# Values stored unsplit, attention operands loaded in pieces, and a new order of sums, splits and bank copies

## The chip, the cores and the metric

The kernel runs on one NeuronCore of a Trainium2 chip. The time is the device time of one execution in microseconds (us), from the runs shown below; less is better.

Five engines work side by side, each in its own program order: TensorE (PE; its weight loads are shown apart as PEld), VectorE (DVE), ScalarE (ACT), GpSimd (POOL) and SyncE (SP), which here only issues DMAs. They wait for each other by semaphores. An instruction that waits holds everything behind it on its engine.

## What is computed

One transformer layer on x, 32 sequences of 64 tokens of width 512, with a context of the same size:

```python
hidden = concat([context, latents], axis=1)          # latents = layernorm(x)
q = latents @ Wq      # 32 heads of 128
k, v = hidden @ Wk, hidden @ Wv   # 4 key/value heads, 8 query heads each
attn = softmax(q k^T / sqrt(128)) ; out = (attn v) @ Wo
x = x + out
x = x + ffn(layernorm(x))   # blocks of 32 hidden rows, one chosen in each
```

All of it is f32. To reach that precision on PE, a product of two f32 matrices is made of three passes: each operand is split into a high part (a rounded copy, written by ACT) and a low part (the rest, written by DVE or POOL), and `three_passes` (L77 to L79) adds high x high, high x low and low x high.

## The kernel before

There are two stages before the feed-forward part: `Project` (queries, keys and values) and `Attend` (scores, softmax, times V, times Wo). `project_and_attend` writes out the order of both by hand, engine by engine.

**Project.** The token groups e = 0..3 are context tiles 0 and 1, context tiles 2 and 3, and the same for the layer-normed x. Each group first computes 8 value units (v = 0..7, 128 tokens each, 12 matmuls) and then its jobs: one job is a pair of heads and is made of seven block products p1..p7 (Strassen's scheme), six matmuls each. Groups 0 and 1 have 2 jobs each (keys), groups 2 and 3 have 18 (keys and queries), 40 in all. The scheme needs sums of weights (`weight_sums`, POOL, four adds a job) and of tokens (`token_sums`, POOL, four adds a group). ACT and DVE split the results: `high_w1`/`low_w1` and `high_w2`/`low_w2` for the weights of the next job, `high_sums`/`low_sums` for the token sums. ACT also copies product banks out (`copy_p1`, `copy_u2`, `copy_u3`, `copy_c21`), and DVE adds to the copies (`add_c11`, `add_c12`, `add_c22`). The plain tokens are split by `plain_high_act` and, from group 1 on, by `plain_low_pool`.

A value unit ends in a bank. `high_v` (ACT, L525) and `low_v` (DVE, L608) split it into `vo`, two buffers deep, and `store_v` (SP, L413) sends both parts to `v_d` in HBM as two DMAs in runs of 128 elements (512 bytes). The PE's `values` waits for `v_low` of the unit two before it. In the program of SP, all 8 `store_v` of a group stand ahead of the next weights (`load_w`) and of the next group's context (`load_context`).

**Attend.** 16 steps (4 tiles x 4 key/value heads) of 8 slots (one sequence each). A slot has 4 score matmuls (shown as 8 records, L932), 4 transposes (L944), one times-V of 3 matmuls and 12 matmuls with Wo. ACT does, per slot, four exponentials (L846), the high part of the transposed probabilities (L856), of one Wo row block (`high_wo`, L863) and of the output (`high_o`, L837); DVE the maxima, the probabilities (L899) and the low parts; POOL the low part of Wo (`low_wo`, L826). Wo comes in row blocks of 256 KB, one a slot, `load_wo` (L802), into two raw buffers and a ring of three split ones.

The queries, keys and values of a step come from HBM by `load_step(u)`: one DMA of 2 MB for the queries, one of 512 KB for the keys, two of 512 KB for the values, already split. In the slot loop it is called for step u+1 at slot 1 of step u, in one piece, ahead of the Wo loads of the later slots.

The first 8 slots run inside the last four jobs of Project, two in each (`MIXED = JOBS - TB // 2`). Step 0 is loaded at job 34, step 1 in the last job, 39. Its query buffer lies over the raw weights, so the load waits for `w_low2` of all jobs, and its key buffer lies over split weights, so that load waits for `p3` of job 38.

## Time and profile before

| | us |
|---|---|
| median of 3 runs | 1615.98 |
| lowest and highest | 1606.6, 1617.26 |
| the profiled execution | 1612.23 |
| its span, first to last instruction | 1610.50 |
| mean granted PE clock over the span | 0.971 of full |

The stages in the trace: Project to about 485 us, the mixed jobs to about 565 us, Attend to about 1205 us, and the feed-forward part to the end. A waiting PE costs time directly wherever PE is the engine that the others follow. The granted clock matters beside it: the clock is granted at one of two levels, 2.4 GHz or half of it. After some pauses of PE the lower one is granted for a few microseconds, and a matmul of 128x512 then takes 0.63 us in the timeline in place of 0.39.

### The profile page before, as it was taken

To read this page: it belongs to the slowest core of one execution; us is meant where nothing else is said; L and a number is where in the kernel's file an instruction comes from. 1 tells how busy PE (TensorE), PEld (TensorE's weight loads), DVE (VectorE), ACT (ScalarE), POOL (GpSimd) and SP (SyncE) were. 2 spreads that over 40 slices of the span, in tenths; PEclk is the share of its full clock that TensorE was granted. 3 is DMA by queue.
4 is the path that set the end of the run, shared out by engine and by line. 5 is a ranking of instruction groups with operands and counts; after the bars stand their busy time and mean duration, and the time that the engine had idled before them with its cause. 6 is when DMAs were issued, how large, how long until landed. Compare 5 with 4: busy or idle time off the path is not lost. (4 is left out here: it accounts for less than half of the span.)

```text
span 1610.5 us, 21824 instructions
## 1 busy us (share of the span) xinstructions
PE 1504.1 (93%) x7384; PEld 1231.1 (76%) x7384; DVE 867.7 (54%) x1599; ACT 751.4 (47%) x1978; POOL 420.1 (26%) x367
## 2 busy tenths in 40 slices
PE   5889999999999689999999999999998999999999
PEld 4677888778887567887788778777876878787776
DVE  5654744434446345665566655555664465564644
ACT  4453455434445346665566555555662441323222
POOL 4543434705432012222222222222242510000000
PEclk8999999999999799999999999999999999999999
DMA  7566544464464455545454545334623212001010
GB/s 227 152 170 180 187 164 160 153 175 160 168 207 149 143 164 162 153 144 164 144 171 144 164 137 169 119 117 125 211 89 107 102 40 79 1 27 53 27 40 26
DMA packets 104667, 212.31 MB, mean 132 GB/s; under 512 B 7408, under 2 KB 40176, under 8 KB 103280
## 3 DMA queue, kind: packets, MB, share of 16 engines
q1 hardware_dynamic: 103408, 205.68, 40.1%
q10 hardware_dynamic: 1152, 5.24, 0.9%
q8 instruction: 62, 1.02, 0.3%
q14 instruction: 45, 0.37, 0.1%
HBM read 143.79 MB, written 67.11 MB: 131 GB/s over the span
## 5 line engine op out<-in xcount | busy, mean ns | idle before, releaser
L826 POOL TENSOR_TENSOR at_wo_s<-at_wo_raw,at_wo_s 128x512 fp32r<-128x512 f32 x128 | 163.8, 1280 | 549.3 <-ACT at_wo_s L863 549.3
L846 ACT ACTIVATE at_e<-bank,at_negmax 128x128 f32<-128x128 f32 x512 | 181.0, 366 | 193.1 <-DVE at_negmax L886 193.0
L77 PE MATMUL bank<-at_wo_s,at_o 128*128 128x512 f32 x512 | 225.8, 441 | 3.1 <-DVE at_o L878 2.9
L79 PE MATMUL bank<-at_wo_s,at_o 128*128 128x512 f32 x512 | 204.9, 400 | 0.0
L78 PE MATMUL bank<-at_wo_s,at_o 128*128 128x512 f32 x512 | 203.9, 398 | 0.0
L932 PEld LDWEIGHTS bank<-at_k,at_q 128*128 128x128 f32 x1024 | 138.2, 199 | 48.1 <-ACT at_e L846 24.8
L77 PE MATMUL bank<-pr_odd,pr_wop 128*128 128x512 f32 x400 | 161.8, 404 | 13.7 <-ACT pr_qo L506 13.7
L932 PE MATMUL bank<-at_k,at_q 128*128 128x128 f32 x1024 | 143.9, 286 | 28.9 <-ACT at_e L846 14.6
L587 DVE SCALAR_TENSOR_TENSOR pr_qo<-bank,pr_qo 128x512 f32<-128x512 f32 x120 | 82.5, 689 | 160.5 <-ACT pr_qo L506 112.7
L878 DVE TENSOR_TENSOR at_o<-bank,at_o 128x512 fp32r<-128x512 f32 x128 | 88.4, 691 | 138.5 <-ACT at_o L837 138.5
L506 ACT ACTIVATE pr_qo<-bank 128x512 f32<-128x512 f32 x160 | 94.8, 595 | 144.6 <-PE bank L79 143.0
L79 PE MATMUL bank<-pr_odd,pr_wop 128*128 128x512 f32 x400 | 158.2, 395 | 0.0
L78 PE MATMUL bank<-pr_odd,pr_wop 128*128 128x512 f32 x400 | 157.8, 394 | 0.0
L863 ACT ACTIVATE at_wo_s<-at_wo_raw 128x512 fp32r<-128x512 f32 x128 | 82.4, 645 | 77.6 <-DMA at_wo_raw<-wo 68.5
L79 PEld LDWEIGHTS bank<-at_wo_s,at_o 128*128 128x128 f32 x512 | 98.2, 192 | 22.7
L899 DVE TENSOR_TENSOR at_prob<-at_e,at_inverse 128x256 f32<-128x256 f32 x256 | 109.2, 426 | 8.7
L897 DVE RECIPROCAL at_inverse<-at_total 128x2 f32<-128x2 f32 x256 | 42.4, 165 | 129.6 <-ACT at_e L846 112.5
L77 PEld LDWEIGHTS bank<-at_wo_s,at_o 128*128 128x128 f32 x512 | 99.4, 194 | 16.0 <-issue 3.7
L78 PEld LDWEIGHTS bank<-at_wo_s,at_o 128*128 128x128 f32 x512 | 99.6, 194 | 12.6
L846 ACT ACTIVATION_READ_ACCUMULATOR at_e<-bank,at_negmax 128x1 f32 x512 | 103.9, 203 | 0.0
L77 PEld LDWEIGHTS bank<-pr_odd,pr_wop 128*128 128x128 f32 x400 | 76.5, 191 | 30.8 <-issue 10.6
L886 DVE TENSOR_REDUCE at_negmax<-bank 128x4 f32<-128x512 f32 x128 | 87.1, 681 | 14.5 <-PE bank L932 14.5
(163 smaller groups left out, 3177.6 us busy)
## 6 DMA issues: line engine op xcount, KB each, us to landing
q_d<-pr_qo SPq DMA_DIRECT2D x64, 512.0 KB, 2.6
at_q<-q_d SPq DMA_DIRECT2D x16, 2048.0 KB, 8.3
at_wo_raw<-wo SPq DMA_DIRECT2D x128, 256.0 KB, 2.7
pr_wraw<-w_pairs SPq DMA_DIRECT2D x40, 512.0 KB, 3.4
v_d<-pr_vo SPq DMA_DIRECT2D x64, 256.0 KB, 3.6
at_v<-v_d SPq DMA_DIRECT2D x32, 512.0 KB, 11.0
k_d<-pr_qo SPq DMA_DIRECT2D x16, 512.0 KB, 3.4
at_k<-k_d SPq DMA_DIRECT2D x16, 512.0 KB, 10.5
```

Source lines behind the costliest of these rows:

```text
L77: nc.tensor.matmul(out, sh, mh, start=start, stop=False, skip_group_check=read_between)
L78: nc.tensor.matmul(out, sh, ml, start=False, stop=False, skip_group_check=read_between)
L79: return nc.tensor.matmul(out, sl, mh, start=False, stop=stop, skip_group_check=read_between)
L506: self.nc.scalar.activation(self.qo_part(job, head, tile), self.of_bank(job, self.bank_a(job)), ACT.Copy, scale=SCALE if self.is_key(job) ...
L587: self.nc.vector.scalar_tensor_tensor(part, of, SCALE if self.is_key(job) else 1.0, part, ALU.mult, ALU.add).then_inc(added, 1)
L826: self.nc.gpsimd.tensor_tensor(to[:, 1], self.wo_raw[:, number % 2], to[:, 0], ALU.subtract).then_inc(self.wo_low, 1)
L846: last = self.nc.scalar.activation(self.e[:, i], self.s_ps[:, i * KEYS:(i + 1) * KEYS], ACT.Exp, bias=self.negmax[:, i:i + 1], accum_out=s ...
L863: self.nc.scalar.activation(self.wo_s[:, number % self.WO_RING, 0], self.wo_raw[:, number % 2], ACT.Copy).then_inc(self.wo_high, 1)
L878: self.nc.vector.tensor_tensor(part[:, 1], self.o_ps[:].rearrange("p (h t) -> p h t", h=HG), part[:, 0], ALU.subtract).then_inc(self.o_low, 1)
L886: self.nc.vector.tensor_reduce(self.negmax[:], self.s_ps[:].rearrange("p (i k) -> p i k", i=4), AXIS.X, ALU.max, negate=True).then_inc(sel ...
L899: self.nc.vector.tensor_tensor(self.prob[:, rows], self.e[:, rows], self.inverse[:, rows].unsqueeze(2).to_broadcast([P, 2, KEYS]), ALU.mul ...
L932: last = self.nc.tensor.matmul(self.s_ps[:, i * KEYS:(i + 1) * KEYS].rearrange("p (k t) -> p k t", k=2), self.q[u % 2][:, i, j], self.k[u ...
```

## The change

Five edits.

1. Value units are copied out by ACT alone (`copy_v`), as f32, into one of four buffers, and stored by one DMA in runs of 512 elements. They are split when a step loads them: 512 KB in two DMAs, in runs of 128 elements, into `v_raw` (one buffer for all steps from 1 on), then `high_v` (ACT) and `low_v` (POOL), two halves each, in slots 6 and 7 of the step before.
2. `load_step` becomes `load_q` (four pieces of 512 KB, slots 0 to 3) and `load_k`, `load_v` (slot 4). Step 0's pieces are spread over jobs 26 to 31. Step 1's queries are loaded in job 38, its keys and values in job 39.
3. The mixed jobs are 35 to 38 in place of 36 to 39. The last job carries only the scores, exponentials and probabilities of slot 8. Wo's first two row blocks are loaded in job 37.
4. In the value phase of a group, `high_sums`/`low_sums` come after units 4, 5, 6 (before: 1, 2, 3). The first job's weight splits come after unit 3, and POOL does `token_sums(0)` ahead of `weight_sums(1)`.
5. In a job, ACT copies `p1` and `c21` (and the output `high_o`) before it splits the next weights; DVE does `add_c12` before `low_w1`; POOL does the next weight sums before the plain splits of the next group.

The core of the diff:

```diff
     def store_v(self, sp, e, v):
-        sp.wait_ge(self.v_low, number + 1)
-        for half in range(2):
-            to = self.v_d[self.KIND[e], T, :, :, :, 2 * m + half].rearrange("s g t d -> t (s g) d")
...
+        sp.wait_ge(self.v_copied, number + 1)
+        sp.dma_start(self.v_d[self.KIND[e], T, m], self.vo[:, number % self.V_OUT]
+                     ).then_inc(self.v_stored[number % self.V_OUT], 16)
...
+    def copy_v(self, act, e, v):
         number = 8 * e + v
         act.wait_ge(self.v_done, number + 1)
+        wait(act, self.v_stored[number % self.V_OUT], 16 * (number // self.V_OUT))
+        self.nc.scalar.activation(self.vo[:, number % self.V_OUT], self.bank_v(e, v)[:], ACT.Copy).then_inc(self.v_copied, 1)
...
     def values(self, pe, e, v):
-            pe.wait_ge(self.v_low, 8 * e + v - 1)
+            pe.wait_ge(self.v_copied, 8 * e + v - 1)
...
+    def load_q(self, sp, u, pair):
...
         elif u == 1:
             sp.wait_ge(pr.w_low2, pr.ALL_JOBS)
         else:
             sp.wait_ge(self.s_done, TB * (u - 1))
+        job = pr.FIRST_JOB[2 + T // 2] + 2 + HG // 2 * g + pair
+        sp.wait_ge(pr.q_stored[job % 2], 32 * (job // 2 + 1))
+        sp.dma_start(self.q[u % 2][:, pair].rearrange("p b t -> p (b t)"),
+                     self.q_d[T, g, pair]).then_inc(self.q_loaded[u % 2], 16)
+    def load_k(self, sp, u):
...
         if u == 1:
             sp.wait_ge(pr.p_done[3], pr.ALL_JOBS - 1)
...
+    def load_v(self, sp, u):
...
+        wait(sp, self.v_low, 2 * u)
         for kind in range(2):
+            sp.dma_start(self.v_raw[min(u, 1)][kind * L:(kind + 1) * L],
+                         self.v_d[kind, T, :, :, g * DH:(g + 1) * DH].rearrange("m (h t) d -> t (m h) d", h=2)
+                         ).then_inc(self.v_loaded, 16)
...
+    def low_v(self, pool, u, half):
+        pool.wait_ge(self.v_high, 2 * u + half + 1)
...
+    def high_v(self, act, u, half):
+        act.wait_ge(self.v_loaded, 32 * (u + 1))
+        if u == 1:
+            act.wait_ge(self.project.p_done[3], self.project.ALL_JOBS)
+        wait(act, self.pv_done, TB * (u - 1))
...
     def times_v(self, pe, k):
         if j == 0:
-            pe.wait_ge(self.v_loaded[u % 2], 32 * (u // 2 + 1))
+            pe.wait_ge(self.v_low, 2 * (u + 1))
...
-        MIXED = JOBS - TB // 2
+        MIXED = JOBS - 1 - TB // 2
...
@@ SP, slot loop
-                if j == 1:
-                    at.load_step(sp, u + 1)
+                if j in range(HG // 2):
+                    at.load_q(sp, u + 1, j)
+                if j == HG // 2:
+                    at.load_k(sp, u + 1)
+                    at.load_v(sp, u + 1)
...
@@ SP, jobs
-                    if job == MIXED - 2:
-                        at.load_step(sp, 0)
-                    if job == JOBS - 1:
+                    part = job - MIXED + 9
+                    if part in range(4):
+                        at.load_q(sp, 0, part)
...
+                    if job == JOBS - 3:
                         for number in range(2):
                             at.load_wo(sp, number)
-                        at.load_step(sp, 1)
+                    if job == JOBS - 2:
+                        for pair in range(HG // 2):
+                            at.load_q(sp, 1, pair)
+                    if job == JOBS - 1:
+                        at.load_k(sp, 1)
+                        at.load_v(sp, 1)
...
@@ ACT, value units and jobs
-                    if v in (1, 2, 3):
-                        pr.high_sums(act, e, v - 1)
+                    if v == 3 and e == 0:
+                        pr.high_w1(act, 0)
+                        pr.high_w2(act, 0)
+                    if v in (4, 5, 6):
+                        pr.high_sums(act, e, v - 4)
...
-                    pr.high_w1(act, job + 1)
                     pr.copy_p1(act, job)
                     if pending(job) is not None:
                         pr.copy_c21(act, job - 1)
                     if k is not None:
                         at.high_o(act, k - 2)
+                    pr.high_w1(act, job + 1)
+                    pr.high_w2(act, job + 1)
+                    if k is not None:
                         at.exponentials(act, k + 1)
-                    pr.high_w2(act, job + 1)
...
@@ ACT and POOL, slot loop
+                if j >= TB - 2:
+                    at.high_v(act, u + 1, j - TB + 2)
...
+                if u > 0 and j >= TB - 2:
+                    at.low_v(pool, u + 1, j - TB + 2)
...
@@ PE, last job
                     pr.p6(pe, job)
-                    if k is not None:
+                    if k is not None and k + 2 < TB:
                         at.scores(pe, k + 2)
+                    if job == JOBS - 1:
+                        at.scores(pe, TB)
```

## Rows read from the trace of the kernel before

**Rows 1.** The page, part 1: busy time, share, instructions of each engine.

```profile
PE 1504.1 (93%) x7384; PEld 1231.1 (76%) x7384; DVE 867.7 (54%) x1599; ACT 751.4 (47%) x1978; POOL 420.1 (26%) x367
```

**Rows 2.** Waits of PE, whole span: releaser, us in total, times, longest.

```profile
PE bank L77 <- DVE at_o L878: 28.5, 15, 5.5
PE bank L77 <- DVE pr_vo L608: 16.4, 6, 10.6
...
PE bank L77 <- DVE pr_wv_s L537: 6.8, 1, 6.8
```

**Rows 3.** Stretches of PE: from:to, length, busy (count), granted clock, DMA share, GB/s.

```profile
0.00:160.00 160.00, 126.56 (x523) 0.93 0.63 181
160.00:480.00 320.00, 315.73 (x1404) 1.00 0.48 172
480.00:535.00 55.00, 52.43 (x266) 0.97 0.42 131
535.00:570.00 35.00, 20.75 (x97) 0.76 0.61 193
570.00:1200.00 630.00, 591.56 (x3193) 0.97 0.48 148
1200.00:1610.00 410.00, 397.12 (x1908) 0.99 0.15 51
```

**Rows 4.** Instructions on the tile pr_wraw: DVE's first weight split, ns min/median/max.

```profile
L574 DVE TENSOR_TENSOR pr_wop<-pr_wraw,pr_wop x40: 1491/1522/3192, 18.3 to 518.9; 128x1280 fp32r<-128x1280 f32 x40
```

**Rows 5.** Timeline of SP, ACT, PE, head: start, length, engine, line, operation.

```profile
47.59 2.43 SPq L374 DMA_DIRECT2D pr_xf<-ctxT  x4
...
53.60 1.29 ACT L463 ACTIVATE pr_odd<-pr_xf 128x512 fp32r<-128x512 f32 x2 [5.98 <-DMA pr_xf<-ctxT]
...
55.52 0.77 PE L77 MATMUL bank<-pr_odd,pr_wop 128*128 128x512 f32 x1 [5.27 <-ACT pr_qo L506]
```

**Rows 6.** Timeline of ACT in group 2: a weight split held by POOL.

```profile
301.50 1.27 ACT L492 ACTIVATE pr_wop<-pr_wraw 128x1280 fp32r<-128x1280 f32 x1 [4.67 <-POOL pr_wraw L428]
```

**Rows 7.** Timeline of SP and PE where attention step 1 starts.

```profile
538.71 0.43 SPq L783 DMA_DIRECT2D at_q<-q_d  x1
...
554.28 2.05 PE L932 MATMUL bank<-at_k,at_q 128*128 128x128 f32 x8 [14.25 <-issue]
```

**Rows 8.** Timeline of SP in attention: query loads of steps 3 and 15.

```profile
613.40 0.38 SPq L783 DMA_DIRECT2D at_q<-q_d  x1
...
1125.03 0.38 SPq L783 DMA_DIRECT2D at_q<-q_d  x1
```

**Rows 9.** Timeline of PE in attention: scores of two slots in a row.

```profile
698.15 1.05 PE L932 MATMUL bank<-at_k,at_q 128*128 128x128 f32 x8
...
702.94 1.05 PE L932 MATMUL bank<-at_k,at_q 128*128 128x128 f32 x8
```

**Rows 10.** Timeline of ACT over a stalled slot.

```profile
737.42 0.37 ACT L846 ACTIVATE at_e<-bank,at_negmax 128x128 f32<-128x128 f32 x1 [2.94 <-DVE at_negmax L886]
...
741.78 0.37 ACT L846 ACTIVATE at_e<-bank,at_negmax 128x128 f32<-128x128 f32 x1 [1.36 <-DVE at_negmax L886]
...
753.44 0.63 ACT L863 ACTIVATE at_wo_s<-at_wo_raw 128x512 fp32r<-128x512 f32 x1 [5.32 <-DMA at_wo_raw<-wo]
```

**Rows 11.** Instructions on the tile at_wo_raw: count, duration min/median/max in ns; landing.

```profile
L863 ACT ACTIVATE at_wo_s<-at_wo_raw x128: 622/649/653, 560.3 to 1224.2; 128x512 fp32r<-128x512 f32 x128
L826 POOL TENSOR_TENSOR at_wo_s<-at_wo_raw,at_wo_s x128: 1262/1277/1343, 561.0 to 1224.9; 128x512 fp32r<-128x512 f32 x128
...
DMA to landing us min/median/max: 2.4/2.7/14.7
```

**Rows 12.** DMA issues: count, KB each, median us to landing.

```profile
at_q<-q_d SPq DMA_DIRECT2D x16, 2048.0 KB, 8.3
...
v_d<-pr_vo SPq DMA_DIRECT2D x64, 256.0 KB, 3.6
at_v<-v_d SPq DMA_DIRECT2D x32, 512.0 KB, 11.0
```

More of the change, by code:

```diff
@@ L312, in __init__ @@
         self.v_done = n.sem("v_done")
-        self.v_high = n.sem("v_high")
-        self.v_low = n.sem("v_low")
-        self.v_stored = [n.sem(f"v_stored{i}") for i in range(2)]
+        self.v_copied = n.sem("v_copied")
+        self.v_stored = [n.sem(f"v_stored{i}") for i in range(self.V_OUT)]
     def group_of(self, job):
@@ L744, in __init__ @@
         self.k_loaded = [n.sem(f"k_loaded{i}") for i in range(2)]
-        self.v_loaded = [n.sem(f"v_loaded{i}") for i in range(2)]
+        self.v_loaded = n.sem("v_loaded")
+        self.v_high = n.sem("v_high")
+        self.v_low = n.sem("v_low")
         self.wo_loaded = [n.sem(f"wo_loaded{i}") for i in range(2)]
@@ L864, in high_wo @@
                                   ACT.Copy).then_inc(self.wo_high, 1)
+    def high_v(self, act, u, half):
+        if u >= self.STEPS:
+            return
+        act.wait_ge(self.v_loaded, 32 * (u + 1))
+        if u == 1:
+            act.wait_ge(self.project.p_done[3], self.project.ALL_JOBS)
+        wait(act, self.pv_done, TB * (u - 1))
+        part = slice(half * TB // 2, (half + 1) * TB // 2)
+        self.nc.scalar.activation(self.v[u % 2][:, 0, part], self.v_raw[min(u, 1)][:, part], ACT.Copy).then_inc(self.v_high, 1)
     def store_x1(self, act, T):
@@ L1060, in _ @@
             set_identity(nc, pool, shared.ident, shared.ident_set, shared.ident_done)
-            for job in range(2):
-                pr.weight_sums(pool, job)
+            pr.weight_sums(pool, 0)
             pr.token_sums(pool, 0)
+            pr.weight_sums(pool, 1)
             for e in GROUP_LIST:
@@ L1075, in _ @@
                         pr.token_sums(pool, e + 1)
+                    if job == MIXED - 2:
+                        for half in range(2):
+                            at.low_v(pool, 0, half)
             for k in range(TB - at.WO_AHEAD, SLOTS + TB):
+                u, j = k // TB, k % TB
                 at.low_wo(pool, k - TB + at.WO_AHEAD)
+                if k == TB:
+                    for half in range(2):
+                        at.low_v(pool, 1, half)
+                if u > 0 and j >= TB - 2:
+                    at.low_v(pool, u + 1, j - TB + 2)
                 part = k - TB * at.DRAIN
@@ L1140, in _ @@
                         at.high_wo(act, k + 1 - TB + at.WO_AHEAD)
+                    if job == JOBS - 1:
+                        at.exponentials(act, TB)
                     pr.copy_u3(act, job)
+                    if job == MIXED - 2:
+                        for half in range(2):
+                            at.high_v(act, 0, half)
                     if job == MIXED - 1:
@@ L1151, in _ @@
                 at.high_wo(act, k - TB + at.WO_AHEAD)
+                if k == TB:
+                    for half in range(2):
+                        at.high_v(act, 1, half)
+                if j >= TB - 2:
+                    at.high_v(act, u + 1, j - TB + 2)
                 if u % GROUPS == 1 and u > 1 and j == 1:
@@ L1199, in _ @@
                     k = first_slot(job)
-                    pr.low_w1(dve, job + 1)
                     if k is not None:
@@ L1205, in _ @@
                         pr.add_c12(dve, job - 1)
+                    pr.low_w1(dve, job + 1)
                     if k is not None:
@@ L1222, in _ @@
                         pr.normalize(dve, 0 if job == 1 else 1 + at_job // 2)
+                    if job == JOBS - 1:
+                        at.maximum(dve, TB)
+                        at.probabilities(dve, TB)
                     pr.add_c22(dve, job)
```

87 lines of the change are left out of this document (40 added, 47 removed).

## The prediction

> **What bounds the kernel now.** I read the page's busy times first. PE is busy 93% of the span, no other engine over 54% (its weight loads, which overlap, aside) [rows 1]. The change leaves PE's matmuls as they are, so it can only win back time in which PE stands still or runs at half clock. The second view, stretches of PE, says where that is [rows 3]. The reader is to see three numbers in each row: length, busy time, granted clock. The idle time is 33.4 us in 0 to 160, 4.3 in 160 to 480, 2.6 in 480 to 535, 14.3 in 535 to 570 and 38.4 in 570 to 1200. The last row, the feed-forward part with 12.9 us idle, has no edited line in it. The third view, PE's waits, names the releasers: DVE's value split L608 (16.4 us) and DVE's output split L878 (28.5 us) [rows 2]. DVE is only the last link there, as the timelines show.
>
> *Head.* PE's first matmul waits 6.8 us for loads and splits [rows 2]; nothing in the change touches that. The wait of 10.6 us is for a value split. In program order DVE stands in `low_sums`, which waits for POOL's token sums, and ACT waits for one of only two `vo` buffers. Then SP, held in 16 stores, issues the next context at 47.59; ACT can split it at 53.60, after 5.98 us of waiting, and the `copy_u2` behind it lets PE go on at 55.52, after 5.27 us [rows 5].
>
> *Group 2.* ACT stands 4.67 us before a weight split that waits for POOL [rows 6], and `copy_p1` stands behind it.
>
> *Transition.* The load of step 1's queries is issued at 538.71 and PE's scores start at 554.28, after 14.25 us of nothing [rows 7].
>
> *Attention.* Two scores in a row are 4.79 us apart [rows 9], so an undisturbed step of 8 slots takes 38.3 us. The query loads of steps 3 and 15, 12 steps apart, are 511.6 us apart [rows 8], 42.6 us a step: 4.3 us are lost in each, 51.8 us in the twelve. The mechanism is in the timeline of ACT: it waits 5.32 us for a Wo block [rows 10]. Such a block lands in 2.7 us as a rule and in 14.7 at worst [rows 11], because it queues behind 3.5 MB of `load_step`, whose 2 MB of queries alone take 8.3 us [rows 12]. ACT works in order, so output split, maxima and exponentials all slip, and PE stops.
>
> **The change part by part.** First what there is to win. In 0 to 160: 33.4 - 6.8 = 26.6 us idle, and a clock of 0.93 over 160 us hides at most 11.2 us more. Part of that falls on idle time, so I take 7 of it (bounds 0 and 11.2): 33.6. In 160 to 480: 4.3. In 480 to 535: 2.6 + 0.03 x 55 = 4.2. In 535 to 570: 14.3 idle, and 0.24 x 35 = 8.4 at most for the clock, mostly under the stall itself; with 2.5 of it 16.8. In 570 to 1200: 38.4 + 0.03 x 630 = 57.3, which agrees with 51.8 for twelve of the steps. Sum: 116.2 us. Now what remains, or is new.
>
> *Values unsplit (edit 1).* 32 DVE splits and half the bytes of the stores go. With 4 buffers and one DMA of 256 KB a unit (3.6 us to land [rows 12], a unit taking 12 x 0.225 = 2.7 us, from 315.73 us for 1404 matmuls [rows 3]) no copy waits for a store. So the 10.6 us go whole. What is late next is the context for group 1: unit 7 ends, ACT copies it and splits the last sum (about 0.6 + 1.3, after the 128x512 copy of 0.65 [rows 11]), SP issues, and 6.0 us pass to the split (53.60 - 47.59 [rows 5]), then about 1.3 for the split and `copy_u2`: 9.2 us. PE meanwhile has p1, p2, p6, p5, 24 x 0.225 = 5.4 us. Remaining wait 3.8, and 1.7 for the clock after it (bounds 0 and 8, since the stores ahead of it are now half as many bytes). I leave 3.4 more for `add_c22` behind the layer norm and other small waits of the head (bounds 0 and 8).
>
> *Added splits.* Each step gets two ACT copies of 0.65 and two POOL subtractions of 1.28 [rows 11]. POOL is busy 26% [rows 1], and its work stands behind `low_wo`. ACT's loop (exponentials to exponentials) takes 741.78 - 737.42 = 4.36 us when it is not held [rows 10], 0.43 less than the slot. With a copy it takes about 4.36 + 0.65 = 5.0, 0.2 over, in slots 6 and 7 alone, and it gains 0.43 in each of the six others; the exponentials of slot k+1 have the rest of slot k before the next scores. Price 0; if that lead is gone, 2 x 0.2 x 14 = 6 us. POOL's work can also lengthen DVE's. The first weight split on DVE takes 1.52 us as a rule and 3.19 at worst, with POOL's adds beside it [rows 4]. In attention only the probabilities have both inputs in SBUF, and POOL now works 2.56 us in a row in two slots; I price it at 0, because `low_wo` starts after the probabilities are done. Each collision at its worst, the length of one POOL operation, would be 2 x 1.28 x 14 = 36 us: a rival below.
> The Trainium skill (SBUF — State Buffer, section "SBUF: two separate sides") has the rule behind this: an operation of DVE with two SBUF inputs and one of GpSimd exclude each other for the whole instruction. The 3.19 us above agree with it.
>
> *Loads in pieces (edit 2).* Slots 0 to 3 move 256 + 512 KB each, which at 2.7 us for 256 KB and 8.3 for 2 MB [rows 11, 12] is over before the next Wo load 4.79 us later. Slot 4 moves keys and values, 1 MB, of it 512 KB in short runs. Bound from above: the two value DMAs at 3.6 each, the price of a value store in the same runs [rows 12], the keys at 2 x 2.7 for two Wo blocks [rows 11]: 12.6 us if nothing overlaps. The next Wo block would then wait 12.6 - 4.8 = 7.8 and land after 10.5. It is issued about a slot and a half before ACT needs it, 7.2 us, so ACT would wait 3.3 us. Bound from below: the 3.5 MB burst cost 14.7 in all, so 1 MB costs 4.2, and nothing waits. I take 0, the lower bound, because the burst's row is the one of such loads side by side; the upper bound is a rival. What stays in attention I put at 2 us, the three places where DVE adds x between the tiles.
> The Trainium skill (DMA: Bandwidth & Descriptors, section "Rules for kernel authors") speaks against this edit: 1 MiB or more per DMA for the best bandwidth, and coalesce. Its own table has 341 GB/s at 1 MB. By the rule the pieces of 512 KB take a little longer in all than the 2 MB; the trace shows 8.3 us for 2 MB and no query load of 512 KB. The sum would not change, as there is time between the pieces.
>
> *Transition (edits 2 and 3).* A mixed job takes 42 x 0.225 + 2 x (4.79 - 12 x 0.225) = 13.6 us. Step 1's queries wait for `w_low2` in job 38, about half a job before job 39, so their 8.3 us are over when slot 8's scores come. The keys wait for p3 of job 38, inside job 39: after it an add and the issue, about 0.65 + 0.43 [rows 7, 11], then 2.7 to 5.4 to land (one or two Wo blocks), against p2 and p6, 12 x 0.225 = 2.7 us, on PE. Wait 1.1 to 3.8, I take 2.5, and 1.3 for clock. Step 1's values are split in slot 8: on POOL 1.28 + 2.56 and on ACT 0.65 after the Wo block, against one slot of 4.79 with the block landing late in it; 1.2 (bounds 0 and 2.6). Left: 5 us.
>
> *Order (edits 3 to 5).* The bank copies no longer stand behind a late weight split, so the 4.3 us of 160 to 480 go, and the 4.2 of 480 to 535 too, as step 0's load comes in pieces. The exponentials now come behind both weight splits; the price is 1 us over four jobs (bounds 0 and 4: 0.65 and 1.3 a job at worst half hidden).
>
> Sum: 116.2 - (3.8 + 1.7 + 3.4) - 2 - 5 - 1 = 99.3 us off. The span becomes 1610.5 - 99.3 = 1511.2, the profiled execution 1.73 more, 1512.9. The median of the runs lies 3.75 above the profiled one; I give 1514.
>
> **Rivals.** (a) The burst of keys and values still holds a Wo block. For it: half of its bytes are in runs of 512 bytes. Against it: 1 MB in place of 3.5. By the upper bound ACT waits 3.3 us a step, PE a part of it, say 2 x 14 = 28 us: 1542. (b) The head or the transition stays held, by the context's load or the keys: most of 33.6 stays in the worst case, half in a likely one, 17 us: 1531. (c) POOL's V splits hold DVE in every step, up to 36 us, with half of it 18: 1532. (d) Slower than before. The one mechanism: ACT, in order, waits in `high_v` for values that land after slot 6. It has three slots, 14.4 us, plus most of one. Values took 11.0 us behind 2.5 MB [rows 12]; now they have 512 KB before them. It decides when the landing passes 18 us, and to lose it all must pass by 99.3 / 14 = 7 us more, 25 us: then 1612 and up. (e) The loss in attention is not the burst, but the slot itself, and a step stays at 42.6 us: 1514 + 55 = 1569. Against it: between stalls 4.79 is exact, and the wait on ACT names the Wo block.
>
> **How the numbers follow.** Forecast 0.70; (a) 0.09; (b) 0.09; (c) 0.05; (e) 0.03; (d) 0.02; 0.02 for a gain within 1%, by several of them. The forecast's own range: all bounds to the good side give 13 us less, 1501, and a little clock; 1498. To hold 8 in 10, and the milder half of (a) and (b), the upper end is 1540. A change of 1% is about what a measurement of this kernel can tell. Faster by more: all but (d) and the last, 0.96; within 1% 0.02; slower 0.02.
>
> **What would show it.** Right: `at_wo_raw` lands in at most 8 us in all steps; query loads of steps 12 apart are 460 to 470 us apart; PE's wait before the scores of slot 8 is under 4 us; no wait on a value split in the head; granted clock 1.00 from 620 to 1190. Wrong: a wait of ACT for `at_wo_raw` or `at_v_raw` in each step (a, d); DVE's probabilities clearly longer where POOL splits V (c); slots over 4.85 us without a wait (e).

## The result, and the profile after

The changed kernel takes 1502.5 us (median of 4 runs, 1499.5 to 1509.7). The kernel before, run on the same chip, takes 1611.3 (1597.7 to 1617.3). The ratio is 0.934, 95% interval 0.927 to 0.942. The forecast was 1514, with a range of 1498 to 1540, and the measured median lies inside it. The profiled execution took 1504.1 us, of which 1502.4 are the span, against 1612.2 and 1610.5 before: 108.1 us less, where 99.3 were forecast.

Part 1 of the page, after, answers to [rows 1].

```profile
PE 1469.1 (98%) x7384; PEld 1215.0 (81%) x7384; DVE 838.2 (56%) x1567; ACT 765.6 (51%) x2010; POOL 448.0 (30%) x399
```

PE has the same 7384 matmuls. It stands still for 1502.4 - 1469.1 = 33.3 us in place of 106.4, so 73.1 of the 108.1 us are idle time won. The other 35.0 are busy time that became shorter, for the most part by a higher granted clock.

The stretches of PE after (length, busy time and count, granted clock, DMA share, GB/s) answer to [rows 3]. The work has moved under them: the last scores of attention start at 1085.9 in place of 1193.9.

```profile
0.00:160.00 160.00, 147.94 (x652) 1.00 0.52 181
160.00:480.00 320.00, 320.00 (x1466) 1.00 0.45 165
480.00:535.00 55.00, 48.50 (x242) 0.97 0.51 175
535.00:570.00 35.00, 35.00 (x198) 1.00 0.46 146
570.00:1200.00 630.00, 621.13 (x3388) 0.99 0.43 141
1200.00:1502.00 302.00, 296.55 (x1449) 1.00 0.10 35
```

The 160 to 480 stretch has no gap left. In 570 to 1200 PE is idle for 8.9 us, but 620 to 1040, nearly eleven steps, has only 0.9 of it. The other 8.0 lie behind 1040, at the end of attention and the start of the feed-forward part (4.8 us before the output splits, 2.9 in the sequencer). The kernel before has the same waits, 5.3 and 2.8 us, between 1140 and 1310. The one stretch at a lower clock ahead of 570 is 480 to 535, where both remaining waits of the transition lie.

The longest waits of PE after (releaser, us in total, times, longest) answer to [rows 2].

```profile
PE bank L77 <- DVE pr_wv_s L534: 6.8, 1, 6.8
PE bank L77 <- DVE at_o L899: 4.8, 2, 2.9
PE bank L953 <- issue: 3.9, 1, 3.9
PE ff_m L1695 <- PEq L1002: 2.9, 1, 2.9
PE bank L77 <- POOL at_wo_s L828: 2.6, 1, 2.6
...
PE bank L77 <- DVE pr_qo L584: 1.8, 1, 1.8
PE bank L77 <- ACT pr_qo L503: 1.5, 1, 1.5
```

DVE's output split had 28.5 us in 15 waits and has 4.8 in 2. No wait of PE on a value split or value copy is left. The first wait, 6.8 us, is the untouched one.

Landing of the Wo blocks after, from the instructions on the tile at_wo_raw; it answers to [rows 11].

```profile
DMA to landing us min/median/max: 2.4/2.6/5.8
```

SP's value loads of attention steps 3 and 15 (start, length, operation, count) show the pace that [rows 8] showed before.

```profile
571.99 1.26 SPq L795 DMA_DIRECT2D at_v_raw<-v_d  x2
...
1033.96 1.26 SPq L795 DMA_DIRECT2D at_v_raw<-v_d  x2
```

(1033.96 - 571.99) / 12 = 38.5 us a step in place of 42.6, with 38.3 for eight undisturbed slots. From step 3 on, loads of keys, one a step, lie 38.2 to 38.3 us apart, and 39.1 at three places, the ones between tiles.

### The profile page after: what moved, and what is told of

It reads as the page before. It is cut to its first block and busy times, and to the rows that moved or that the text cites. A ratio compares the mean times of both kernels' runs of the same rounds, so it can differ in the third digit from the quotient of the medians.

```text
span 1502.4 us, 21949 instructions
## 1 busy us (share of the span) xinstructions
PE 1469.1 (98%) x7384; PEld 1215.0 (81%) x7384; DVE 838.2 (56%) x1567; ACT 765.6 (51%) x2010; POOL 448.0 (30%) x399
## 5 line engine op out<-in xcount | busy, mean ns | idle before, releaser
L77 PE MATMUL bank<-at_wo_s,at_o 128*128 128x512 f32 x512 | 222.0, 434 | 5.6 <-DVE at_o L899 2.9
L79 PE MATMUL bank<-at_wo_s,at_o 128*128 128x512 f32 x512 | 202.4, 395 | 0.0
L78 PE MATMUL bank<-at_wo_s,at_o 128*128 128x512 f32 x512 | 200.9, 392 | 0.0
L77 PE MATMUL bank<-pr_odd,pr_wop 128*128 128x512 f32 x400 | 159.4, 399 | 2.4 <-ACT pr_qo L503 1.5
L79 PE MATMUL bank<-pr_odd,pr_wop 128*128 128x512 f32 x400 | 156.2, 391 | 0.0
L78 PE MATMUL bank<-pr_odd,pr_wop 128*128 128x512 f32 x400 | 156.1, 390 | 0.0
L953 PEld LDWEIGHTS bank<-at_k,at_q 128*128 128x128 f32 x1024 | 134.1, 192 | 17.5 <-issue 4.3
L953 PE MATMUL bank<-at_k,at_q 128*128 128x128 f32 x1024 | 136.1, 276 | 5.1 <-issue 3.9
L79 PEld LDWEIGHTS bank<-at_wo_s,at_o 128*128 128x128 f32 x512 | 96.3, 188 | 21.9
L77 PEld LDWEIGHTS bank<-at_wo_s,at_o 128*128 128x128 f32 x512 | 97.2, 190 | 18.2 <-issue 3.3
L78 PEld LDWEIGHTS bank<-at_wo_s,at_o 128*128 128x128 f32 x512 | 97.5, 191 | 12.4
L420 POOL TENSOR_TENSOR pr_wraw<-pr_wraw 128x256 f32<-128x256 f32 x40 | 34.6, 866 | 214.6 <-DMA pr_wraw<-w_pairs 214.6
L1589 ACT ACTIVATE ff_hidden<-ff_h 128x512 f32<-128x512 f32 x56 | 33.5, 598 | 122.5 <-PE ff_h L79 122.5
L1636 DVE SCALAR_TENSOR_TENSOR ff_hidden<-ff_m,ff_hidden 128x512 f32<-128x512 f32 x56 | 38.7, 691 | 99.5 <-PE ff_m L1709 99.5
```

What stands on the lines that cost most here:

```text
L77: nc.tensor.matmul(out, sh, mh, start=start, stop=False, skip_group_check=read_between)
L78: nc.tensor.matmul(out, sh, ml, start=False, stop=False, skip_group_check=read_between)
L79: return nc.tensor.matmul(out, sl, mh, start=False, stop=stop, skip_group_check=read_between)
L953: last = self.nc.tensor.matmul(self.s_ps[:, i * KEYS:(i + 1) * KEYS].rearrange("p (k t) -> p k t", k=2), self.q[u % 2][:, i, j], self.k[u ...
L1636: nc.vector.scalar_tensor_tensor(hidden[:, i], m_ps[1][:], 0.0, hidden[:, i], ALU.max, ALU.mult).then_inc(used_done, 1)
```

## The experiments

Medians in us, with the lowest and highest run in brackets. Ratios are to the kernel before, run beside each group on the same chip (1604.3 for a1 to a4, 1609.7 for b1 to b4, 1610.0 for c1 to d3). The changed kernel was not run again in these groups. Differences below are to its 1502.5 from another chip; where they are small, a4 and b4, which behave like it, are the better comparison within their groups.

| run | edit | median | ratio, 95% interval |
|---|---|---|---|
| a1 | before, loads in pieces | 1542.8 (1540.2 to 1546.7) | 0.961 (0.956 to 0.966) |
| a2 | after, a step's loads at once | 1526.7 (1518.8 to 1535.9) | 0.951 (0.944 to 0.958) |
| a3 | after, edit 4 undone | 1520.2 (1516.1 to 1520.6) | 0.946 (0.941 to 0.952) |
| a4 | after, two value buffers | 1502.8 (1501.0 to 1505.8) | 0.936 (0.932 to 0.941) |
| b1 | after, edit 5 undone | 1509.4 (1507.4 to 1513.0) | 0.940 (0.937 to 0.944) |
| b2 | after, last job mended | 1497.6 (1493.4 to 1505.5) | 0.934 (0.930 to 0.938) |
| b3 | after, one more ACT copy a slot | 1529.6 (1527.9 to 1536.8) | 0.953 (0.950 to 0.957) |
| b4 | after, queries at once | 1503.8 (1501.3 to 1515.2) | 0.938 (0.934 to 0.943) |
| c1 | before, edit 4 alone | 1595.9 (1592.8 to 1604.5) | 0.993 (0.990 to 0.996) |
| d1 | after, value stores doubled | 1507.4 (1501.0 to 1515.1) | 0.937 (0.934 to 0.940) |
| d2 | before, edits 2, 4 and 5 | 1542.7 (1537.9 to 1544.8) | 0.958 (0.956 to 0.961) |
| d3 | after, queries and keys at once | 1508.1 (1500.3 to 1512.1) | 0.937 (0.934 to 0.940) |

**The burst in attention.** The theory: 3.5 MB issued at once hold a Wo block back, and all engines slip behind ACT. The rival (e): the slot itself is too long. a1 is the kernel before with nothing but this taken away.

```
-                if j == 1:
-                    at.load_step(sp, u + 1)
+                if j <= HG // 2:
+                    at.load_piece(sp, u + 1, j)   # j 0..3: 512 KB of queries; 4: keys, values
```

> The kernel before with one edit: in the slot loop, the step load comes in pieces (queries 512 KB in each of slots 0 to 3, keys and values, still 1 MB of split values, in slot 4). All else as before. If the burst behind the Wo blocks is what costs attention its 4.3 us a step: about 50 to 55 us off, 1611 to about 1558, query loads of steps 3 and 15 then 12 x 38.4 = 461 us apart, and Wo blocks land in under 8 us. If the loss lies in the slot itself or in the splits' order: about 1611, and still 512 us apart. The 14 us wait before slot 8 and the waits of the head stay in both cases.

Measured: 1542.8, 61.5 us off, where 50 to 55 were expected; that counted 12 steps, and 14 loads of 4.3 us each make 60. Steps take 38.5 us on average (38.3, and 39.0 between tiles), and a block lands in 7.6 us at worst. a2 is the opposite edit on the changed kernel: slot 1 issues all of the next step.

```
-                if j in range(HG // 2):
-                    at.load_q(sp, u + 1, j)
-                if j == HG // 2:
+                if j == 1:
+                    for pair in range(HG // 2):
+                        at.load_q(sp, u + 1, pair)
```

> The changed kernel with one edit undone: all four query pieces, the keys and the values of a step are issued together at slot 1 again (3 MB). If the burst is the cause: 3 MB last about 12 us, Wo blocks land in about 12, ACT waits 3 to 5 us a step, and 35 to 50 us come back, to about 1545. If the pieces brought nothing: 1503.

Measured: 1526.7, only 24 more, where 35 to 50 were expected. The waits of ACT for Wo blocks, over the whole span (us in total, times, longest), go with the burst: before, a1, a2.

```profile
ACT at_wo_s L863 <- DMA at_wo_raw<-wo: 68.5, 17, 7.9
```

```profile
ACT at_wo_s L880 <- DMA at_wo_raw<-wo: 5.0, 3, 3.3
```

```profile
ACT at_wo_s L873 <- DMA at_wo_raw<-wo: 39.0, 16, 4.0
```

In a2 the burst is 3.0 MB, as the values have half their bytes. Two query loads that are 11 steps apart show what is lost.

```profile
607.12 2.04 SPq L775 DMA_DIRECT2D at_q<-q_d  x4
...
1048.98 1.82 SPq L775 DMA_DIRECT2D at_q<-q_d  x4
```

That is 40.2 us a step, 1.7 more than in the changed kernel, against 4.1 for 3.5 MB. The loss does not go with the bytes, so it has a limit somewhere. b4 and d3 look for it, with 2.0 and 2.5 MB issued in slot 1 and the rest in slot 4.

```
+                if j == 1:
+                    for pair in range(HG // 2):
+                        at.load_q(sp, u + 1, pair)
+                    at.load_k(sp, u + 1)          # d3 only
                 if j == HG // 2:
-                    at.load_k(sp, u + 1)          # d3 only
                     at.load_v(sp, u + 1)
```

> The changed kernel with the four query pieces of a step (2 MB) issued together in slot 1, and keys and values still in slot 4. 3.5 MB at once made a Wo block land after 14.7 us and cost 4.3 us a step, 3.0 MB 11.3 us and 1.8 a step. If the loss begins only when a Wo block lands later than its lead of about 7 us, 2 MB (8.3 us for the queries) lands it at 6 to 8: 0 to 0.3 us a step, 1502 to 1507. Rival, that the loss goes with the bytes at once: (2.0 of 3.0 MB) x 1.8 = 1.2 a step, 1502.5 + 17 = 1519.

> The changed kernel with a step's queries and keys (2.5 MB) issued in slot 1 and only the values in slot 4. Measured so far: 2.0 MB at once, a Wo block lands after 6.9 us at worst and nothing is lost; 3.0 MB, 11.3 us and 1.8 us a step; 3.5 MB, 14.7 and 4.3. The landing grows by 4.4 to 6.8 us per MB, so 2.5 MB lands the block after about 9.1; the loss runs 0.74 us for each us of landing and is zero at 8.9. A limit there: at most 0.3 us a step, 1502 to 1507. Rival, a limit at 7 us, just above what 2.0 MB showed: 2.1 x 0.74 x 14 = 22 us, or by the straight line from there to 11.3 about 0.9 a step, 1515.

Measured: 1503.8 and 1508.1. The second median would speak for a loss, but its traced execution (1501.1 us) shows none: steps of 38.5 us, and the same waits of ACT for Wo blocks as in the changed kernel (5.1 us in 3; 5.9 in 3 there). The spread between its runs may have another place, treated below. The worst landing of a Wo block is read between 555 and 1050 us, where attention runs alone; the loss of a step is taken against the changed kernel's 38.5 us:

| issued at once | kernel | worst landing, us | loss a step, us |
|---|---|---|---|
| 1.0 MB | after | 4.6 | 0 |
| 1.5 MB | a1 | 7.6 | 0 |
| 2.0 MB | b4 | 6.4 | 0 |
| 2.5 MB | d3 | 7.3 | 0 |
| 3.0 MB | a2 | 11.3 | 1.7 |
| 3.5 MB | before | 14.7 | 4.1 |

For these loads the limit lies between 2.5 and 3.0 MB. What the last 0.5 MB adds are the values, in runs of 512 bytes, so the bytes and the kind of load are not told apart. The prediction gave a Wo block a lead of 7.2 us. Measured on one block of the changed kernel (timelines of SP and ACT), it is 655.34 - 647.78 = 7.56 us from the issue to ACT's split:

```profile
647.78 0.33 SPq L804 DMA_DIRECT2D at_wo_raw<-wo  x1
...
655.34 0.65 ACT L873 ACTIVATE at_wo_s<-at_wo_raw 128x512 fp32r<-128x512 f32 x1
```

Landings of up to 7.3 us fit into that, and 11.3 do not. So it was not needed to spread the queries over four slots: to take the keys and values, or the values alone, three slots away was enough. b4 and d3 still load the queries in four DMAs of 512 KB; one of 2 MB beside them was not run. The Trainium skill (DMA: Bandwidth & Descriptors, section "Rules for kernel authors") asks for 1 MiB or more per DMA. Here a load of 512 KB lands in 3.6 us as a rule (median in the changed kernel), four make 14.4 in turn against 8.3 for one of 2 MB [rows 12], and that has no price, since each has a slot of 4.8 us to itself. The rule is one of bandwidth, and what held this stage was the landing of a small load.

**The lead of ACT.** The prediction put the added value copies at 0, since ACT's loop takes 4.36 us against a slot of 4.79. b3 adds a copy to every slot.

```
         wait(act, self.pv_done, k - 1)
+        if k >= TB:
+            self.nc.scalar.activation(self.spare[:], self.pT_ps[:], ACT.Copy)
```

> The changed kernel with one more 128x512 copy on ACT in every slot of the attention from slot 8 on (about 0.6 us; its result is not used). The prediction held that ACT's loop has 4.36 us of work against a slot of 4.79, so that copies in two of eight slots cost nothing. If that is the size of the lead: the loop becomes 4.95, 0.16 over, in slots 0 to 5, and more in 6 and 7, where the value copies stand: 0.16 x 6 + 0.8 x 2 = 2.6 us a step, 14 steps: about 36 us more, 1539. Rival, that part of the 4.36 was waiting and the lead is longer (ACT is busy 51% of the span): slots stay at 4.79, time 1502 to 1510.

Measured: 1529.6, 27 more, where 36 were expected: the loop becomes 4.85 us, not 4.95. Its length of 4.36 is the size that was read. The start of the exponentials in five slots of b3, the third left out (timeline of ACT):

```profile
660.30 0.37 ACT L857 ACTIVATE at_e<-bank,at_negmax 128x128 f32<-128x128 f32 x1 [1.36 <-DVE at_negmax L910]
...
665.15 0.37 ACT L857 ACTIVATE at_e<-bank,at_negmax 128x128 f32<-128x128 f32 x1 [1.36 <-DVE at_negmax L910]
...
674.83 0.37 ACT L857 ACTIVATE at_e<-bank,at_negmax 128x128 f32<-128x128 f32 x1 [1.36 <-DVE at_negmax L910]
...
680.19 0.37 ACT L857 ACTIVATE at_e<-bank,at_negmax 128x128 f32<-128x128 f32 x1 [1.35 <-DVE at_negmax L910]
```

660.30 to 665.15 is 4.85, that is 4.36 + 0.49: a copy of 0.61 us adds 0.49, since the next instruction starts before it ends (in this trace the copy starts at 661.69 and the one behind it at 662.16). In a slot with a value copy too it is 680.19 - 674.83 = 5.36, and PE waits. The same view of the changed kernel, through both slots with a value copy:

```profile
624.73 0.37 ACT L856 ACTIVATE at_e<-bank,at_negmax 128x128 f32<-128x128 f32 x1 [1.35 <-DVE at_negmax L907]
...
629.61 0.37 ACT L856 ACTIVATE at_e<-bank,at_negmax 128x128 f32<-128x128 f32 x1 [1.36 <-DVE at_negmax L907]
...
634.48 0.37 ACT L856 ACTIVATE at_e<-bank,at_negmax 128x128 f32<-128x128 f32 x1 [1.36 <-DVE at_negmax L907]
...
639.10 0.37 ACT L856 ACTIVATE at_e<-bank,at_negmax 128x128 f32<-128x128 f32 x1 [1.35 <-DVE at_negmax L907]
```

4.88 and 4.87 us: ACT falls back by 0.09 and 0.08, twice, and makes it good in the next slot (4.62). The value copies overrun their slots by less than a tenth of a microsecond, and cost nothing.

**The head.** The prediction gave the 10.6 us before a value split to the old storing, two buffers and a split ahead of each store. Two runs on the changed kernel tell this apart from the order of the token sums.

```
     V_OUT = 4                                  # a4: 2
```

> The changed kernel with two value buffers in place of four. If the one DMA of 2.0 us is what freed the copies, two buffers are enough, since units are 2.7 us apart: within 2 us of 1503. If four buffers were needed: waits of ACT for the stores in each value phase and 5 to 10 us more.

```
             pr.weight_sums(pool, 0)            # a3
-            pr.token_sums(pool, 0)
             pr.weight_sums(pool, 1)
+            pr.token_sums(pool, 0)
```

(In a3, ACT's and DVE's first weight splits and sum splits also go back to their earlier places.)

> The changed kernel with edit 4 undone (token sums split after units 1, 2, 3, first job's weight splits ahead of the units, POOL's sums in the old order). The prediction put the 10.6 us wait of the head down to the value splits and their two buffers, so by it at most 3 us come back: 1503 to 1506. Rival: the wait was ACT and DVE standing in the token sums for POOL. Then PE waits about 8 us after unit 5 again and runs at half clock after it: 1511 to 1514.

Measured: 1502.8 and 1520.2. a3 lies beyond both of its expectations. Two buffers cost nothing (ACT waits once for a store, 2.3 us, PE never); the old order costs 17.6 us, 17.4 against a4 on the same chip. Some 5 of them are a wait of another kind, the third row below, which has its own paragraph at the end of this section. The long waits of PE come back in a3 though nothing is split before a store (timeline of PE, three waits of the head):

```profile
32.60 0.77 PE L77 MATMUL bank<-pr_wv_s,pr_even 128*128 128x512 f32 x1 [6.83 <-ACT pr_vo L522]
48.77 0.47 PE L77 MATMUL bank<-pr_odd,pr_wop 128*128 128x512 f32 x1 [3.49 <-ACT pr_qo L503]
...
73.00 0.76 PE L77 MATMUL bank<-pr_even,pr_wop 128*128 128x512 f32 x1 [7.11 <-DVE pr_qo L584]
```

This looks as if edit 4 alone had been it. c1 puts that to the proof on the kernel before, and d1 gives the changed kernel the old bytes of its value stores.

```
+            pr.token_sums(pool, 0)             # c1: before, with edit 4 alone
             pr.weight_sums(pool, 1)
-            pr.token_sums(pool, 0)
```

> The kernel before (1611.3 us) with edit 4 alone: POOL's token sums ahead of the second job's weight sums, and the first weight splits and the splits of the sums later in the value phase of ACT and DVE. Undone in the changed kernel this edit cost 17.6 us. If it is worth that by itself: 1592 to 1596, and no wait of 10 us for a value split in the head. Rival, the prediction's attribution, that this wait came from the value splits and the two buffers of the old storing, so that the new order needs edit 1: 1603 to 1611, with the 10.6 us still there.

```
+        sp.dma_start(self.v_x[self.KIND[e], T, m], self.vo[:, number % self.V_OUT]   # d1
+                     ).then_inc(self.v_stored[number % self.V_OUT], 16)
```

> The changed kernel (1502.5 us) with every value unit stored a second time, to a scratch area that nothing reads: the bytes and the count of value stores as before, without the DVE splits. It prices the halved stores of edit 1. If the copies never wait for a store, since four buffers cover it, and the loads of the context don't queue behind them: 1502 to 1504. Rival, that the context of group 1 comes later behind twice the stores (the prediction's bound was 8 us): 1506 to 1511, with a longer wait of PE for the bank copy near 39 us.

c1: 1595.9, 14 us off, within 1.0% of the kernel before. The time is that of the first expectation, but the wait did not go: its 10.6 us became 7.2. The timelines of PE and ACT in c1 say what holds now:

```profile
31.81 0.77 PE L77 MATMUL bank<-pr_wv_s,pr_even 128*128 128x512 f32 x1 [7.20 <-DVE pr_vo L608]
51.46 0.77 PE L77 MATMUL bank<-pr_odd,pr_wop 128*128 128x512 f32 x1 [5.18 <-ACT pr_qo L506]
...
23.92 0.60 ACT L525 ACTIVATE pr_vo<-bank 128x512 fp32r<-128x512 f32 x1 [5.47 <-DMA v_d<-pr_vo]
```

ACT waits 5.47 us for a store to free a buffer. In a3 the same wait of PE stands behind the sums (ACT waits for POOL there: 5.00 us before the split of the first sum). So there were two causes, each of which covers the other: the sums of POOL, and the stores. With one gone, PE waits some 7 us for the other. Only with both gone is the wait gone. Which part of the old storing it takes is open in part. d1 has double bytes but four buffers and no split, a4 has two buffers but half the bytes, and in neither does PE wait for a value copy; so neither is enough alone. DVE's split between copy and store was not tried alone, nor was any pair of the three.

**Edit 5.** b1 puts the weight splits back around the bank copies, and POOL's first piece ahead of its weight sums.

```
+                    pr.high_w1(act, job + 1)
                     pr.copy_p1(act, job)
...
-                    pr.high_w1(act, job + 1)
-                    pr.high_w2(act, job + 1)
                     if k is not None:
                         at.exponentials(act, k + 1)
+                    pr.high_w2(act, job + 1)
```

> The changed kernel (1502.5 us) with the old order inside a job: weight splits of ACT and DVE around the bank copies, and POOL's first piece before the weight sums. The prediction gave this edit 4.3 us in 160 to 480 and a part of 4.2 in 480 to 535, less 1 for the later exponentials. If that holds: 1508 to 1511, ACT again some 4.7 us before a weight split that waits for POOL in group 2, and about 4 us idle on PE there. Rival, that this wait of group 2 also came from the token sums' old order and its late stores: 1502 to 1504, no wait of that kind.

Measured: 1509.4, 6.9 more, and 5.5 more than b4 on the same chip; the intervals of the two overlap, so the waits carry this reading. ACT's wait of [rows 6] is back to the hundredth, and there is a second place that the prediction did not name, in the head (timelines of ACT and PE in b1):

```profile
36.12 1.27 ACT L489 ACTIVATE pr_wop<-pr_wraw 128x1280 fp32r<-128x1280 f32 x1 [3.95 <-POOL pr_wraw L425]
...
277.16 1.27 ACT L489 ACTIVATE pr_wop<-pr_wraw 128x1280 fp32r<-128x1280 f32 x1 [4.67 <-POOL pr_wraw L425]
...
38.02 0.76 PE L77 MATMUL bank<-pr_odd,pr_wop 128*128 128x512 f32 x1 [5.08 <-ACT pr_qo L503]
```

The 5.08 us of PE stand against 1.49 in the changed kernel: 3.6 us more; 160 to 480 has 2.4 us idle in place of none.

**The transition.** b2 takes the two waits that are left between jobs 38 and 39 and attention step 1.

```
+            for number in (2, 3):
+                at.load_wo(sp, number)
             for tile in range(2):
                 pr.store_job(sp, JOBS - 1, tile)
...
-                    if job == JOBS - 1:
-                        at.scores(pe, TB)
                     pr.p5(pe, job)
...
+                    if job == JOBS - 1:
+                        at.scores(pe, TB)     # after p7; p4 and p3 ahead of scores(TB + 1)
```

(ACT and DVE also copy and add their last banks ahead of the exponentials and maxima of slot 8.)

> The changed kernel with three moves in the last job: Wo blocks 2 and 3 are loaded ahead of job 39's store, the scores of slot 8 come after p7 with p4 and p3 ahead of those of slot 9, and ACT and DVE copy and add their last banks ahead of the work of slot 8. If the changed kernel's 3.86 us before the scores of slot 8, the 2.64 us of POOL before Wo block 2 (a part of it on PE) and the half clock after them are what they seem: 4 to 7 us less, 1496 to 1499, and a clock of 1.00 throughout 480 to 620. Rival, that the wait only moves, to p4 or to the drain of the projection's banks: 1501 to 1504, with a new wait of PE at p4, p3 or the scores of slot 9.

Measured: 1497.6, and 6.2 less than b4 on the same chip. In its trace PE waits once between 480 and 570, for 1.18 us before the scores, and 535 is reached with 53.8 us busy of 55 in place of 48.5. The span of the profiled execution is 1495.5, 6.9 less. This is the fastest of all versions run, though its interval and that of the changed kernel overlap. What the two waits were, from the timelines of PE and SP of the changed kernel:

```profile
505.93 1.99 PE L953 MATMUL bank<-at_k,at_q 128*128 128x128 f32 x8 [3.86 <-issue]
524.43 0.47 PE L77 MATMUL bank<-at_wo_s,at_o 128*128 128x512 f32 x1 [2.64 <-POOL at_wo_s L828]
...
514.51 1.82 SPq L403 DMA_DIRECT2D q_d<-pr_qo  x2
516.38 0.42 SPq L804 DMA_DIRECT2D at_wo_raw<-wo  x1
```

The first is the load of the keys, issued at 500.55, 5.4 us before PE goes on. The second is Wo block 2, which SP can't issue before the last job's store at 514.51. Its transfer is slow besides: it lands in 5.0 us, not 2.6, and ACT splits it at 521.45 after waiting 2.25 us for it. An issue some 2.6 us earlier or a landing in the usual time would each have about sufficed; b2, which issues the block at 503.07, doesn't tell them apart.

**All but edits 1 and 3.** d2 is a1 with edits 4 and 5 added. The first two steps' loads stay as they were, too.

> The kernel before (1611.3 us) with edits 2, 4 and 5, but the values still split before the store and the first two steps' loads and the mixed jobs as they were. By the single prices (pieces alone 61.5 us in an earlier run, edits 4 and 5 undone in the changed kernel 17.6 and 6.9): 1611 - 86 = 1525, so that edits 1 and 3 together are worth 22. If edit 1 were needed for the head: 1535 to 1543, the value of the pieces alone. If edit 1 were worth nothing beside the others, what is left is the wait before the scores of slot 8 (11.4 in place of 3.9 us) and its clock: 1510 to 1515.

Measured: 1542.7. By their ratios, 0.958 and 0.961, it can't be told from a1, so edits 4 and 5 brought nothing clear here without edit 1, though edit 4 alone brought some 14 us in c1. PE's idle time in 0 to 160 is 31.9 us in d2, 32.4 in a1 and 27.1 in c1. A part of this is seen in d2's waits: PE waits 6.84 us for a value split, as in c1, and 6.97 us at a place where a1 waits 1.37 and c1 1.36. That place needs a paragraph of its own. The rest, from d2 to the changed kernel, some 35 to 40 us, belongs to edits 1 and 3 and the early loads of edit 2 together (PE still waits 12.2 us before slot 8 in d2); neither edit 1 nor edit 3 was run alone.

**A wait that depends on a phase.** While it normalizes a token tile in the head, DVE runs four operations of one kind. Their time, all four together, in four kernels (timeline of DVE; the changed kernel first, where the second row is the next tile, then b1, b3 and d1):

```profile
50.43 5.14 DVE L563 TENSOR_SCALAR pr_x_in<-pr_x_in,pr_meanvar,pr_rstd 128x512 f32<-128x512 f32 x4
...
66.99 1.92 DVE L563 TENSOR_SCALAR pr_x_in<-pr_x_in,pr_meanvar,pr_rstd 128x512 f32<-128x512 f32 x4
```

```profile
55.45 4.10 DVE L563 TENSOR_SCALAR pr_x_in<-pr_x_in,pr_meanvar,pr_rstd 128x512 f32<-128x512 f32 x4
```

```profile
53.32 7.88 DVE L563 TENSOR_SCALAR pr_x_in<-pr_x_in,pr_meanvar,pr_rstd 128x512 f32<-128x512 f32 x4
```

```profile
54.44 8.95 DVE L565 TENSOR_SCALAR pr_x_in<-pr_x_in,pr_meanvar,pr_rstd 128x512 f32<-128x512 f32 x4
```

POOL, in d1, beside the last row:

```profile
50.27 5.36 POOL L436 TENSOR_TENSOR pr_odd<-pr_xf,pr_odd 128x512 fp32r<-128x512 f32 x4
55.59 2.56 POOL L443 TENSOR_TENSOR pr_xf<-pr_xf 128x1024 f32<-128x1024 f32 x1
58.29 2.34 POOL L446 TENSOR_TENSOR pr_xf<-pr_xf 128x1024 f32<-128x1024 f32 x1
60.70 2.40 POOL L448 TENSOR_TENSOR pr_xf<-pr_xf 128x1024 f32<-128x1024 f32 x1
```

1.92 us with POOL idle. Beside POOL's short operations (four in 5.4 us) it is 5.14. Where DVE comes 4 us later, it meets the long ones, of 2.4 us each, waits about one of them for each of its own, and needs 8.95. What counts is where POOL stands, not the time: b1 comes later still, at 55.45, but there POOL has operations of 0.7 to 0.9 us at that moment, and it takes 4.10. The bank add behind it is late, and PE waits 7.07 us in place of 1.76. Of the fourteen traces the duration is 4.09 or 4.10 in four (before, a1, b1, c1), 5.13 to 5.15 in five, 7.88 in one, and 8.94 or 8.95 in four (a2, a3, d1, d2) with a wait of PE of 7.0 us. The Trainium skill (SBUF — State Buffer, section "SBUF: two separate sides") says that a DVE operation in a two-port mode, or with two SBUF inputs, and one of GpSimd exclude each other for the whole instruction. Which mode this one runs in no row shows; its times agree with the rule, and add that the price depends on which of POOL's operations is met. This wait also marks how far the head has come: PE is past it at 75.05 before, 56.31 after, 73.00 in a3, 70.94 in c1, 64.13 in d1 and 77.16 in d2.

It may account for a part of the spread inside the kernels, too: the changed one has 1499.5 and 1509.7, b4 1501.3 and 1515.2, d3 1500.3 and 1512.1. Where the traced run of such a kernel had the long wait (a2, b3, d1), it was among the longest of its kernel. But c1, without it in the traced run (4.09), spreads from 1592.8 to 1604.5, and that run was the longest; the kernel before (4.10) spreads by 20 us. That the other long runs had it is argued, not shown. For d1 and d3 it means that a median of 5 us above the changed kernel's is not yet a cost of their edits: both have runs at 1501 and below. Whether doubled stores make the long wait more frequent stays open.

## Why the prediction came out as it did

**Attention, 57.3 us to win, 2 left.** Held. Steps of 38.5 us; 620 to 1040 has 0.9 us idle at a granted clock of 1.00. The sign "1.00 from 620 to 1190" did not quite come: it is 0.99, and 0.93 in 1100 to 1150, since that stretch now takes in the start of the feed-forward part. The mechanism, a Wo block behind a burst, was shown by a1 and a2 from both sides. The 2 us for the places between tiles stand as three steps of 39.1 us beside 38.3, 0.8 each, 2.4 in all. Rival (e) falls with a1. What the prediction had not seen is the limit. a2, with the values halved and all at once, loses 1.7 us a step in place of 4.1, so a good part of this gain would probably have come with edit 1 alone; a2 also cuts the queries into four DMAs, and edit 1 alone was not run.

**Rival (a), keys and values still too much.** Priced at 0 in the forecast, and 0 it was. A block lands in 5.8 us at worst, against 10.5 by the upper bound; values land in 3.8 to 6.7 us, so (d), which needed 18, was far away.

**Added splits, 0.** Held, by b3's loop and the two slots above. DVE's probabilities take 427 ns on average, with POOL's value splits (1.29 us each) in the same slots, so rival (c) did not come.

**Head, 33.6 to win, 8.9 left.** The sum held: 12.1 us idle, less the 6.8, leave 5.3 at a clock of 1.00. The attribution failed. The step "With 4 buffers and one DMA of 256 KB a unit ... So the 10.6 us go whole" gave it all to edit 1. By a3 and c1 it takes edits 1 and 4 together: with either one missing, about 7 us of it stay. The prediction had named both waits, DVE behind POOL's sums and ACT behind a store, and then costed only one. That the head's sum still came out near is partly luck, as the change made both edits. The context's load was mis-sized: 3.8 + 1.7 us stood for it, 1.49 was measured. SP issues it at 32.39, and ACT splits it at 37.20, 4.8 us later in place of 6.0.

**Order, 4.3 + 4.2 to win, 1 left.** 160 to 480 has no gap, and b1 shows the cause. Undoing it costs 5.5 to 6.9; of the 6.0 us of waits that come back, 3.6 are in the head, which the prediction did not name for this edit.

**Transition, 5 us left.** 3.86 and 2.64 us of waits and 0.03 x 55 = 1.7 of clock: 8.2. The wait for the keys was put at 2.5, with bounds of 1.1 to 3.8; 3.86 is the upper one, as the keys took about 5.3 us to land. The other wait was missed: the prediction followed SP's queue for queries, keys and values, but not for the Wo block that stands behind the last store (and lands in 5.0 us, where 2.7 is the rule). The 1.2 us for the value splits in slot 8 did not come. Rival (b), with 17 us left over in head and transition, did not come either: the head was 3.6 us better than forecast, the transition 3.2 worse. That these two cancel in the sum is luck.

**The clock.** This is the term that makes the forecast 8.8 us too long in the profiled sum. Idle time was forecast to shrink by 86.2 - 13.9 = 72.3 us, and shrank by 73.1. Busy time was forecast to shrink by 30.0 - 3.0 = 27.0, and shrank by 35.0. The prediction took 7 of 11.2 us in the head and 2.5 of 8.4 in 535 to 570, as "part of that falls on idle time", and nothing for 1200 to 1610 at 0.99 (4.1 us). So the term left for it was too small by 8.0 us. How large a reduction was right can't be read from [rows 3]: 0.01 of clock over 630 us is 6.3. By the mean clock of the whole span, 0.971 and 0.997, the low clock took 46.7 us before and 4.5 after, 42.2 less, while busy time shrank by 35.0. So a reduction was right in kind, of 7 us in 42 at least, where the prediction gave up 14.3 of the 44.3 in its rows. Nor is all of the 35.0 shown to be the clock: in b3 a step is 1.45 us longer than in the changed kernel (39.8 against 38.3 us), idle time explains only 0.8 of it, and the clock is 1.00 in both from 620 to 1040.

**From the profiled execution to the median.** The prediction said 3.75 us more and then gave 1514, 1.1 above its 1512.9, without a reason. Measured, the median lies 1.6 below the profiled execution. With the 8.8 us above, this makes the miss of 11.5.

## What to carry to other kernels

Where a small load with a short lead shares the queues with a large prefetch, what counts is how much is issued at once: here up to 2.5 MB cost nothing and 3.0 began to cost. Compare the small load's landing behind the burst with its lead, here 7.5 us; a burst split in two, a few slots apart, was enough. A wait that two resources can cause does not go with either of them; follow both before one edit is credited, and expect single edits to add up badly (61.5 us and 14 alone, 108 in all). And after every reordering, read each in-order queue, SP's too, for what now stands behind the moved item.

## What was not expected of the hardware

- A Wo block lands in 2.6 us as a rule. Behind 1.5 to 2.5 MB it took at most 6.4 to 7.6 us, behind 3.0 MB 11.3 and behind 3.5 MB 14.7; up to 7.6 this cost nothing that a step shows.
- Four identical DVE operations take 1.92, 4.10, 5.14, 7.88 or 8.95 us according to which POOL operations run beside them; between the changed kernel and d1, 4 us of delay at their start cost 3.8 more.
- A copy of 0.61 us added to ACT's loop lengthens it by 0.49 (b3).
- The time lost to the granted clock, by its mean over the span, shrank by 42.2 us, and PE's busy time by 35.0: not all of it was time in which PE worked.
